# Mamba-2 mixer and FP4 feed-forward on one core: gate and up projection in three column groups instead of four, score product over 128 rows with a zero half

## The diff under test

The gate and up weights are stored as [gate 0:512 | up 0:512 | gate 512:704, up 512:704], and `ffn_up` makes them in three groups of 512, 512 and 384 columns, so 18 matmuls to a tile in place of 24; ScalarE's Silu and VectorE's product run over 512 and 192 columns in place of twice 352. The score product takes all 128 rows: its second operand is a new tile c_only, with C in partitions 0 to 63 (one more DMA in each block) and zeros, set once, in partitions 64 to 127. The list of products of a block gets four names shorter, 66 in place of 70, so names that follow `ffn_up` get other banks. At the end of a block `out` and `sumsq` of tile 3 had banks 4 and 5 and now have banks 0 and 1; the first group of `ffn_up` of tile 1 has bank 0 before and after.

```diff
@@ -220,6 +220,7 @@
         xc = [xcs[:, 0], xcs[:, 1]]
         xd = sb("xd", [P, ZT, BLOCK])
         c2 = arena[:, part + part // 2:part + part // 2 + BLOCK]
+        c_only = arena[:, part + part // 2 + BLOCK:part + part // 2 + 2 * BLOCK]
         xdt = sb("xdt", [P, 2, HEADS, P])
         scm = sb("scm", [P, 2, P])
         att = sb("att", [P, 2, HEADS, P])
...
@@ -250,6 +251,10 @@
         banks = [ctx.enter_context(nc.psum_tensor(f"bank{b}", [P, 512], F32)) for b in range(8)]
 
 
+        ff_cols = [0, 512, 1024, 2 * FF]
+        F0 = ff_cols[1]
+        assert ff_cols[2] == 2 * F0 and F0 == 4 * P and F0 < FF < 2 * F0
+
         jobs, ahead = [], set()
 
         def job(*name, of_next=False):
...
@@ -258,9 +263,8 @@
                 ahead.add(name)
 
         def ffn_jobs(t):
-            for j in range(2):
-                job("gate", t, j, of_next=(t == 0))
-                job("up", t, j, of_next=(t == 0))
+            for j in range(len(ff_cols) - 1):
+                job("ff", t, j, of_next=(t == 0))
 
         def scan_in_jobs(t):
             job("xtok", t, of_next=(t == 0))
...
@@ -350,12 +354,12 @@
                 n = (min(m0 * P + 4 * P, DT0 + HEADS)) - m0 * P
                 moves.append(([raw_in[:, m, k * P:(k + 1) * P] for m in ms], n, P,
                               (win_hi[:, k, m0 * P:m0 * P + n], win_lo[:, k, m0 * P:m0 * P + n])))
-            for raw, c0 in ((raw_gate, 0), (raw_up, FF)):
-                for m0 in range(0, FT, 4):
+            for raw, to in ((raw_gate, (0, 2 * F0)), (raw_up, (F0, F0 + FF))):
+                for c0, m0 in zip(to, (0, 4)):
                     ms = range(m0, min(m0 + 4, FT))
                     n = min(m0 * P + 4 * P, FF) - m0 * P
                     moves.append(([raw[:, m, k * P:(k + 1) * P] for m in ms], n, P,
-                                  (wgu_hi[:, k, c0 + m0 * P:c0 + m0 * P + n], wgu_lo[:, k, c0 + m0 * P:c0 + m0 * P + n])))
+                                  (wgu_hi[:, k, c0:c0 + n], wgu_lo[:, k, c0:c0 + n])))
         for k0 in range(0, ZT, 2):
             moves.append(([raw_out[:, m, k * P:(k + 1) * P] for k in (k0, k0 + 1) for m in range(2)],
                           2 * DIM, P, (wout_t[:, k0:k0 + 2, :].rearrange("p k d -> p (k d)"),)))
...
@@ -395,7 +399,7 @@
 
         loaded = signal("loaded", 1, 16)
         stored = signal("stored", 1, 16)
-        c_moved = signal("c_moved", 1, 32)
+        c_moved = signal("c_moved", 1, 48)
 
         stats_done = signal("stats_done", TILES)
         mv_done = signal("mv_done", 1)
...
@@ -485,9 +489,9 @@
             bank.read_by["u", k] = (u2t_done, k)
             bank.read_by["q", k] = (xqt_done, k)
         for t in range(TILES):
+            bank.read_by["ff", t, 0] = (sg_done, 2 * t)
             for j in range(2):
-                bank.read_by["gate", t, j] = (sg_done, 2 * t + j)
-                bank.read_by["up", t, j] = (h_done, 2 * t + j)
+                bank.read_by["ff", t, 1 + j] = (h_done, 2 * t + j)
                 bank.read_by["ht", t, j] = (ht_done, 2 * t + j)
             for name, by in (("seg", decay_done), ("xtok", xdt_done), ("score", bw_done),
                              ("sumsq", rq_done), ("out", out_done)):
...
@@ -547,6 +551,7 @@
                 sp.wait_ge(*ce_done.at(at.plus(-1)))
                 sp.sem_inc(waited, 1)
                 sp.wait_ge(*scm_done.at(at.plus(-1)))
+                sp.dma_start(c_only[0:STATE, :], xc[h][STATE:P, XT - 1, :]).then_inc(c_moved.sem, 16)
                 sp.dma_start(c2[0:STATE, :], xc[h][STATE:P, XT - 1, :]).then_inc(c_moved.sem, 16)
                 sp.dma_start(c2[STATE:P, :], xc[h][STATE:P, XT - 1, :]).then_inc(c_moved.sem, 16)
 
...
@@ -620,14 +625,13 @@
 
             def ffn_up(at, t):
                 pe.wait_ge(*xqt_done.at(at))
-                for j in range(2):
-                    for name, c0 in (("gate", j * FH), ("up", FF + j * FH)):
-                        b = bank.of(name, t, j)
-                        pe.wait_ge(*bank.emptied(at, name, t, j))
-                        for n, (k, wt, x) in enumerate(thrice(wgu_hi, wgu_lo, xqt)):
-                            mm = nc.tensor.matmul(banks[b][:, 0:FH], x[:, k, t * P:(t + 1) * P],
-                                                  wt[:, k, c0:c0 + FH], start=(n == 0), stop=(n == 3 * KT - 1))
-                        mm.then_inc(bank.filled_sem[b], 1)
+                for j, (c0, c1) in enumerate(zip(ff_cols, ff_cols[1:])):
+                    b = bank.of("ff", t, j)
+                    pe.wait_ge(*bank.emptied(at, "ff", t, j))
+                    for n, (k, wt, x) in enumerate(thrice(wgu_hi, wgu_lo, xqt)):
+                        mm = nc.tensor.matmul(banks[b][:, 0:c1 - c0], x[:, k, t * P:(t + 1) * P],
+                                              wt[:, k, c0:c1], start=(n == 0), stop=(n == 3 * KT - 1))
+                    mm.then_inc(bank.filled_sem[b], 1)
 
             def steps(at):
 
...
@@ -687,7 +691,7 @@
                 pe.wait_ge(*c_moved.at(at))
                 pe.wait_ge(*bank.emptied(at, "score", t))
                 nc.tensor.transpose(banks[b][:, 0:P], xc[h][:, XT - 1, cols], ident[:, :])
-                nc.tensor.matmul(banks[b][:, P:2 * P], xc[h][0:STATE, XT - 1, cols], c2[0:STATE, cols],
+                nc.tensor.matmul(banks[b][:, P:2 * P], xc[h][:, XT - 1, cols], c_only[:, cols],
                                  start=True, stop=True).then_inc(bank.filled_sem[b], 1)
 
             def scan_out(at, h, t):
...
@@ -850,11 +854,11 @@
                     act.activation(dst[:, k, :], banks[b][:, :], ACT.Copy).then_inc(done.sem, 1)
 
             def gates(at, t):
-                for j in range(2):
-                    b = bank.of("gate", t, j)
-                    act.wait_ge(*bank.filled(at, "gate", t, j))
+                for j, (c0, c1) in enumerate(((0, F0), (F0, FF))):
+                    b = bank.of("ff", t, 2 * j)
+                    act.wait_ge(*bank.filled(at, "ff", t, 2 * j))
                     act.wait_ge(*(h_done.at(at, 2 * t - 2 + j) if t else h_done.at(at.plus(-1), 2 * TILES - 2 + j)))
-                    act.activation(sg[:, j * FH:(j + 1) * FH], banks[b][:, 0:FH], ACT.Silu).then_inc(sg_done.sem, 1)
+                    act.activation(sg[:, c0:c1], banks[b][:, 0:c1 - c0], ACT.Silu).then_inc(sg_done.sem, 1)
 
             def softplus(at):
 
...
@@ -1107,6 +1111,8 @@
 
             pool.wait_ge(moved[0], reads[0])
             pool.wait_ge(moved[1], reads[1])
+            pool.memset(c_only[STATE:P, :], 0.0).then_inc(zeros_done, 1)
+            pool.wait_ge(zeros_done, 2)
             pool.sem_inc(weights_moved, 1)
 
             def h_over_scale(at, t):
...
@@ -1431,14 +1437,13 @@
 
             def h_make(at, t):
 
-                for j in range(2):
-                    b = bank.of("up", t, j)
-                    dve.wait_ge(*bank.filled(at, "up", t, j))
+                place, last = two_before(at, t)
+                dve.wait_ge(*bank.filled(place, "ht", last, 1))
+                for j, (c0, c1, from_) in enumerate(((0, F0, 0), (F0, FF, FF - F0))):
+                    b = bank.of("ff", t, 1 + j)
+                    dve.wait_ge(*bank.filled(at, "ff", t, 1 + j))
                     dve.wait_ge(*sg_done.at(at, 2 * t + j))
-                    if j == 0:
-                        place, last = two_before(at, t)
-                        dve.wait_ge(*bank.filled(place, "ht", last, 1))
-                    dve.tensor_tensor(hv[:, t % 2, j * FH:(j + 1) * FH], sg[:, j * FH:(j + 1) * FH], banks[b][:, 0:FH],
+                    dve.tensor_tensor(hv[:, t % 2, c0:c1], sg[:, c0:c1], banks[b][:, from_:from_ + c1 - c0],
                                       ALU.mult).then_inc(h_done.sem, 1)
                 dve.wait_ge(*h_done.at(at, 2 * t + 1))
                 dve.tensor_reduce(hs[:, t % 2], hv[:, t % 2].rearrange("p (b e) -> p b e", e=FP4), AX.X, ALU.max,
...
```

More of the change, by code:

```diff
@@ L1021, in body @@
                     sums_high(nxt)
-                    turned(nxt, "q", xqt[0], xqt_hi_done, bank.filled(at, "up", TILES - 1, 1))
+                    turned(nxt, "q", xqt[0], xqt_hi_done, bank.filled(at, "ff", TILES - 1, 2))
                 h_turned(at, 2)
@@ L1574, in body @@
                     sums_low(nxt)
-                    rest(nxt, "q", xqt, xqt_hi_done, xqt_done, bank.filled(at, "up", TILES - 1, 1))
+                    rest(nxt, "q", xqt, xqt_hi_done, xqt_done, bank.filled(at, "ff", TILES - 1, 2))
                 with_skip(at, 3)
```

## What the kernel has to compute

```python
x = L0_attn_u                                   # 16 sequences x 1024 tokens x 256, float32
xn = layernorm(x)
return x + mamba2(xn) + ffn(xn)

def mamba2(u):                                  # INNER 512, 4 heads of 128, state 64, chunks of 64 tokens
    u = layernorm(u) * x_norm_w + x_norm_b
    z, xBC, dt_raw = split(u @ l2norm(in_proj_w).T * DIM ** -0.5)
    x, B, C = split(silu(causal_conv(xBC, conv_w) + conv_b))      # 512, 64, 64 channels
    dt = softplus(dt_raw + dt_bias)
    y = chunk_scan(x, dt, -exp(A_log), B, C) + D * x
        # scores = einsum('bcin,bcjn->bcij', C, B); att = scores * decay * dt; y_intra = att @ x
        # y_inter = C * exp(cum) @ states carried over from earlier chunks
    g = y * silu(z)
    return (g * rsqrt(mean(g ** 2) + eps) * rms_w) @ l2norm(out_proj_w).T

def ffn(x):                                     # 704 hidden columns, blocks of 16 rounded to FP4
    h = silu(fp4(x) @ fp4(w_gate).T) * (fp4(x) @ fp4(w_up).T)
    return fp4(h) @ fp4(w_down).T
```

## Baseline

| what | value |
|---|---|
| median of 3 runs (lowest to highest) | 2449.26 us (2446.77 to 2450.99) |
| the profiled execution's own time | 2448.72 us |
| its span | 2447.0 us |
| PE (TensorE matmul) | 94% busy, 14146 instructions |
| PEld (weight load) | 80% |
| DVE (VectorE) | 82% |
| ACT (ScalarE) | 58% |
| POOL (GpSimd) | 55% |
| mean granted clock of TensorE | 0.995 of full speed |
| share of PE in the chain that ended last | 73% |

### Its profile

One profiled execution on the slowest core, in us unless ns is written; L12 is line 12 of the kernel. 1 busy time (PEld: TensorE's weight loads), 2 busy tenths in 40 slices (PEclk: granted clock), 3 DMA queues, 4 the chain that ended last, 5 costly groups with the idle time before them and its releaser, 6 DMA issues.

```text
span 2447.0 us, 45022 instructions
## 1 busy us (share of the span) xinstructions
PE 2311.4 (94%) x14146; PEld 1958.1 (80%) x14146; DVE 2018.7 (82%) x3782; ACT 1416.3 (58%) x2932; POOL 1349.8 (55%) x1284
## 2 busy tenths in 40 slices
PE   0599999999999999999999999999999999999998
PEld 0478888888888888888888888888888888888887
DVE  7778888988888988888887888888888898888884
ACT  0465666565666556656656656646656656566653
POOL 2065555665555566455566555556555566555555
PEclk9999999999999999999999999999999999999999
DMA  2000000000000000000000000000000000000000
GB/s 81 13 1 23 24 23 22 8 22 21 23 24 23 6 24 18 24 23 24 5 23 20 23 24 23 15 14 18 24 23 24 15 13 24 18 24 23 23 5 18
DMA packets 44453, 50.17 MB, mean 21 GB/s; under 512 B 3820, under 2 KB 39408, under 8 KB 44144
## 3 DMA queue, kind: packets, MB, share of 16 engines
q1 hardware_dynamic: 42104, 45.82, 6.2%
q10 hardware_dynamic: 2040, 0.54, 0.1%
HBM read 21.19 MB, written 16.78 MB: 16 GB/s over the span
## 4 chain that ended last, share of the span: by engine, by line
PE 73%; DVE 11%; issue 5%; DMA 3%; ACT 2%; POOL 1%; DVEq 1%; ACTq 0%; SPq 0%; POOLq 0%
PE bank L613 14%; PE bank L628 12%; PE bank L736 11%; PE bank L745 7%; DVE xcs L1429 6%; PE bank L714 5%; PE bank L709 3%; PE bank L701 3%; PE bank L600 2%; PE bank L726 2%; PE bank L684 2%; PE bank L690 2%; DMA u_in<-in_L_attn_u 2%; PE bank L666 1%; PE bank L652 1%
## 5 line engine op out<-in xcount | busy, mean ns | idle before, releaser
L1429 DVE SCALAR_TENSOR_TENSOR xcs<-xraw,cw,xcs 128x512 f32<-128x512 f32 x480 | 432.3, 953 | 3.0 <-ACT xcs L886 3.0
L736 PE MATMUL bank<-wdown_t,ht 128*128 128x256 f32 (+1 forms) x1536 | 379.4, 389 | 0.8 <-ACT ht L951 0.8
L628 PE MATMUL bank<-wgu_hi,xqt_hi 128*128 128x352 f32 x1024 | 347.5, 339 | 7.7 <-ACT arena L921 4.9
L628 PE MATMUL bank<-wgu_hi,xqt_lo 128*128 128x352 f32 x1024 | 331.4, 324 | 0.0
L628 PE MATMUL bank<-wgu_lo,xqt_hi 128*128 128x352 f32 x1024 | 331.0, 323 | 0.0
L736 PEld LDWEIGHTS bank<-wdown_t,ht 128*128 128x128 f32 (+1 forms) x1536 | 271.7, 190 | 72.3 <-issue 43.4
L1115 POOL TENSOR_TENSOR hv<-hv,hrs 128x704 f32<-128x704 f32 x128 | 177.9, 1390 | 245.7 <-DVE hrs L1451 245.7
L857 ACT ACTIVATE sg<-bank 128x352 f32<-128x352 f32 x256 | 112.1, 464 | 268.2 <-PE bank L628 267.5
L1136 POOL TENSOR_TENSOR gsq<-gsq 128x256 f32<-128x256 f32 x128 | 100.2, 783 | 283.7 <-ACT gsq L938 283.7
L1131 POOL TENSOR_TENSOR g<-g,arena 128x512 f32<-128x512 f32 x128 | 184.8, 1444 | 128.5 <-DVE g L1486 128.5
L745 PE MATMUL bank<-wout_t,g 128*128 128x256 f32 x1024 | 252.6, 389 | 0.0
(11 more groups left out here) (193 smaller groups left out, 5628.9 us busy)
## 6 DMA issues: line engine op xcount, KB each, us to landing
u_in<-in_L_attn_u SPq DMA_DIRECT2D x32, 512.0 KB, 3.5
out<-u_in SPq DMA_DIRECT2D x32, 512.0 KB, 2.9
arena<-xcs SPq DMA_DIRECT2D x64, 128.0 KB, 2.3
arena<-in_L_attn_in_proj_w SPq DMA_DIRECT2D x1, 1152.0 KB
hv<-in_L_ffn_w_down SPq DMA_DIRECT2D x1, 704.0 KB
arena<-in_L_ffn_w_gate SPq DMA_DIRECT2D x1, 640.0 KB
arena<-in_L_ffn_w_up SPq DMA_DIRECT2D x1, 640.0 KB
g<-in_L_attn_out_proj_w SPq DMA_DIRECT2D x1, 512.0 KB
```

Of the source, the lines that this page charges most:

```text
L628: mm = nc.tensor.matmul(banks[b][:, 0:FH], x[:, k, t * P:(t + 1) * P], wt[:, k, c0:c0 + FH], start=(n == 0), stop=(n == 3 * KT - 1))
L736: nc.tensor.matmul(banks[b][:, DIM:2 * DIM], ht[0:w, t % 2, k, :], wdown_t[0:w, k, :], start=(k == 0), stop=(k == FT - 1))
L1429: dve.scalar_tensor_tensor(out=xc[h][:, m, :], in0=xraw[:, m, j:j + BLOCK], scalar=cw[:, m, j:j + 1], in1=xc[h][:, m, :], op0=ALU.mult, op ...
```

## Forecast, written ahead of the run

The prediction took TensorE to bound the kernel where the change acts. Its terms, -1 (groups) - 32 (score product) + 39 (bank wait) - 8 (normalized input), gave -2 us, so 2447 us, with a range of 2433 to 2464 us.

## Timing with the edit

The kernel now needs 1.0% more time.

The changed kernel took 2477.3 us (median; 2476.29 to 2478.3) against 2450.12 us for the kernel before: 27 us more by the medians. The ratio is put at 1.0102 with a 95% interval of 1.0085 to 1.0120, so the kernel is 1.0% slower. The span of the profiled execution is 2476.5 us.

A forecast was written before the change was run, and what follows sets the result against it.

The forecast's parts named there:

- 1 us saved by the wider groups: Gate/up projection on TensorE: 3.83 us a tile becomes 3.82 us, about 1 us less over 128 tiles.
- 32 us by the score product: scan_in on TensorE: without the switch to 64 rows, an average 0.25 us less over 128 tiles, 32 us.
- 39 us lost at a PSUM bank: Tile 1's first group waits for VectorE to add tile 3's output in bank 0: 1.25 us in 31 block changes.
- 8 us back from a shorter wait for the normalized input: TensorE's wait for the normalized input shrinks by the bank wait, as its chain starts at the same output: 8 us.
- TensorE bounds the kernel where the change acts: Starting point: only the pitch of matmuls and what TensorE waits for count.
- The reading of the trace behind it: scan_in's seven passes should need some 0.8 us but take 1.15 us; the rest is the switch to 64 rows and back.
- the bank wait wins: Counter-case: the switch of rows costs TensorE only 0.12 us a tile, 15 us in all, so 2464 us; slower overall 0.33.
- main case: Score product on TensorE saves 0.3 us before full products, half that before the column-split product; sum -2 us, 2447 us.

## Review

### Why the prediction was wrong

The forecast was 2447 us, as a sum of four terms: 1 us saved by the wider groups, 32 us by the score product, 39 us lost at a PSUM bank, and 8 us back from a shorter wait for the normalized input. The measured time was 2477.3 us, 27 us above the kernel before. It failed because the savings of TensorE were counted as savings of the kernel: it began from "TensorE bounds the kernel where the change acts".

**Main cause: the bank wait.** The list of products became four names shorter, so the output of a block's last tile and the first gate/up group of the next block share bank 0, and TensorE must wait until VectorE has summed the output. This step was right in kind: 1.29 us a block against 1.25 us forecast (from the start of the last output products to the end of the first projection 10.16 us in place of 8.88 us). Both halves were measured. The changed kernel with only its old bank numbers back took 2453.8 us, 23.5 us less. The kernel before with only this wait added took 2473.4 us, 21.6 us more. The term was too large, 39 us for 22 to 24 us. With the wait alone, 1.35 us a block were added at the bank, but the 0.26 us a block for the normalized input vanished and the wait for the x tiles fell from 0.87 to 0.76 us, so the median block grew by 0.98 us; and the five blocks that a late load had stretched to between 73.7 and 75.3 us were gone (behind the first, none is over 73.6 us). That error alone would have made the forecast too high; what follows outweighs it.

**The step that failed: 32 us from the score product.** TensorE did save it, 1.12 us in each block (the four scan inputs take 3.15 us in place of 4.27 us), 35 us in all. The reading of the trace behind it held: among products over 128 rows, the score product over 64 rows cost time beyond its own matmuls. The Trainium skill says in "TensorEngine Tiling (Array Packing)", section "Key Properties", that a change of tiling mode drains TensorE; the trace agrees, with 1.15 us for seven passes before and 0.77 us when all of them use 128 rows. But the kernel got next to nothing from it. With the score product alone it took 2457.7 us, 6 us more than before: the normalized input then came 1.6 to 2.1 us late in about every other block, and 10 of these waits were followed by TensorE's lower clock. With three groups and the old banks it took 2453.8 us with the new score product and 2456.2 us with the old one. With the input's load made early it took 2441.0 us with it and 2441.6 us without. What the term is worth with the new banks was not run by itself. TensorE was 94% busy and had 73% of the chain that ended last, and still it does not set the time alone: a second loop of the same length runs beside it. ScalarE works nearly without a gap from tile 0's x tiles to its first Silu of the next tile: 12.47 us before and 12.38 us with the new score product, so of 0.36 us saved on TensorE there 0.09 us arrive. VectorE's stream goes on from there for 59 us to the last tap of the convolution, with 2.3 to 2.5 us idle in the two kernels with the early load, and the last x tile and its transposes follow 0.7 us later: 72.55 us round the loop with the new score product, 72.51 us without it. In the changed kernel's chain that ended last (start, duration, engine and line), the pieces between the first projection and the turned input are nearly all VectorE's, with 1.03 us of GpSimd between, and at the end ScalarE's:

```profile
1021.35 0.36 DVE hv L1446
1021.74 0.90 DVE hs L1449
...
1024.38 1.41 DVE stats L1234 x4
...
1031.40 0.94 DVE xv L1253
...
1035.93 0.90 ACT u2n L830 x2
1036.84 0.12 issue
1036.95 1.09 PE bank L605 x8
```

A shorter TensorE therefore only waits longer at the places where the loops meet: for the normalized input, for less_sum (a step of VectorE that frees a PSUM bank), for the x tiles. In the kernel before those three were together 1.13 us a block, in the changed one 1.78 us.

**The term of 8 us was used up again.** The forecast had the chain behind the wait for the normalized input start at the same output, so that the wait would shrink by what the bank adds. That part held. With the bank wait alone this wait fell from 7.9 us to nothing, and VectorE's own wait for the load, here before and with the change, fell too:

```profile
DVE stats L1228 <- DMA u_in<-in_L_attn_u: 19.3, 27, 4.6
DVE stats L1234 <- DMA u_in<-in_L_attn_u: 4.6, 1, 4.6
```

But the faster score product brings TensorE to the same place earlier, and that makes the wait anew: 17.9 us with the early load against none without the new product. With the new product and three groups, the new banks take it from 23.2 us (old banks) to 8.0 us, which happens to be the 7.9 us of before, though it is now 16 waits of up to 0.5 us in place of 8 of up to 1.9 us.

**A term that was left out: the order on ScalarE.** The forecast gave the groups 1 us less and nothing more. They cost TensorE nothing and gain it nothing, as forecast (3.92 us a tile in both, the median). Alone they made the kernel 4.5 us slower (2456.2 us). ScalarE's second Silu of tile 0 now needs the last group of the projection, and in its stream it stands ahead of the last x tiles: from VectorE's last tap to the transposes of the x tiles 0.73 us passed before and 1.08 us with the groups alone (means of 30 blocks), which is nearly all of the 0.37 us by which the median block grew. That this order causes the 4.5 us is read from the traces; a kernel with the two swapped was not run.

Put in one after the other, the parts add up: three groups with the old banks +4.5 us (2451.7 to 2456.2 us), the score product on top of them -2.4 us (2453.8 us), the new banks on top of both +23.5 us (2477.3 us), together 25.6 us. Their order matters, as the score product alone cost 6 us. The prediction had named "the bank wait wins" as its strongest counter-case, at 2464 us, by a smaller saving on TensorE; the saving on TensorE was even larger than its main case, and next to none of it counted.

### What to carry to other kernels

An engine that is 94% busy can still have another loop of equal length beside it. Before counting a saving, follow it past the next two or three places where the engine meets others: its waits there, however short, say how near the other loop is, and what the engine saves beyond them is lost. Where buffers are numbered round a ring, a shorter list moves every name behind it: look at the pair that now meets at the seam. When work is regrouped, look in each consumer's in-order stream at what stands behind the piece that comes later.

### What the runs showed of the hardware

Some waits of TensorE of 1.7 to 2.1 us were followed by a lower clock. With the score product alone, ten waits of 1.73 to 2.10 us for the normalized input were followed by a stretch (from the transposes of that input to VectorE's read of the step products) of 9.3 to 9.4 us in place of 7.74 us; the granted clock behind each of the ten was 0.50 (1.2 GHz). In that kernel waits of 1.61, 1.67 and in one case 2.07 us left the stretch at 7.74 us. In the kernel before, waits of up to 1.45 us left it at 7.7 us, and one of 1.91 us, with the clock at 0.50 behind it, made it 9.36 us. The Trainium skill, "TensorE: Matmul & The Clock Gate", section "What's actually happening", says that an idle TensorE falls to 1.2 GHz; these rows agree on the level. So a late load cost 1.7 us beyond the wait itself, some 17 us in ten blocks, and a change that makes TensorE faster can cost it its clock.

The same VectorE instructions took longer in the changed kernel, 25.7 us in three groups: `ve` 20.1 us for 9.6 us, `hs` 34.8 us for 25.0 us, `dtn` 30.6 us for 25.2 us, with the same operands and counts. The other kernels show that each goes with a part of the change, and that they are not the 23.5 us of the banks: with the old banks `hs` and `dtn` are as long in 2453.8 us, and with the early load `ve` is as long in 2441 us. `ve` takes 19.9 to 20.1 us in all four kernels with the bank wait or the early load and 9.5 to 13.0 us in the others. `hs` takes 34.8 to 36.4 us in the three kernels with three groups and 24.7 to 28.3 us in the rest. `dtn` takes 30.4 to 30.6 us with the new score product, save 22.3 us where it is alone, and 17.8 to 27.7 us without it. What holds these instructions was not tried.
